# One ring of eight PSUM banks in the narrow attentions, and one weighing burst per four tiles of probabilities in the wide one

## The chip, the cores and the metric

The kernel runs as one program on the 8 NeuronCores of one Trainium2 chip, without exchange between them. Each of the four batch elements has two cores. Both compute all 512 tokens of the first three blocks, and each computes its own 256 tokens from the last block on. The metric is the device time in microseconds (us) of the slowest core.

## The reference

Four blocks run one after the other on `x` of 4 x 512 tokens x 256, in float32. Each has self-attention, cross-attention to 64 context tokens and a feed-forward part, all under layer norms modulated by a condition vector. The attentions of interest:

```python
# blocks 0, 2 and 3: 16 heads of 16 ("narrow"); block 1: 16 heads of 64 ("wide")
scores = jnp.einsum('bhnd,bhmd->bhnm', q, k) * HD ** (-0.5)
p = jax.nn.softmax(scores, axis=-1)
o = jnp.einsum('bhnm,bhmd->bhnd', p, v)
# block 1 rotates q and k first:
q = _rope(q, sq, cq)
k = _rope(k, sk, ck)
```

In block 3, q and k are per-head layer norms of the same normalised rows, and v is those rows themselves.

## The kernel before, in words

Every engine's program is written out by hand, in order, with explicit semaphore waits. An engine works strictly in that order, so an instruction that waits holds back all behind it on that engine.

**Narrow self-attention** (class `Narrow`) serves three places: block 0 and block 2 with 512 queries, 16 steps each (`attend_self`), and block 3 with the core's 256 queries, 8 steps (`attend_own`). The 16 heads form 4 groups `g` of 4 heads, and a head's 16 dimensions lie in a 32-row band, so the four heads of a group use the four row bands of TensorE side by side. A step `s` is one tile of 128 tokens of one group; `blocks` is the number of steps in a group (4, or 2 in block 3), `lag` the same number. Its parts, and who takes part:

- `score(s)`: TensorE makes four banks of 128 queries x 512 keys (L792). VectorE finds each row's maximum (`find_max`, L868, semaphore `maxed`), which frees the bank.
- `turn_max(g)`: once the group's maxima are there, TensorE transposes them (L799) and VectorE subtracts them from the queries (`shift`, L875).
- `score_t(s)`: TensorE makes the scores again, transposed (L811), four banks. ScalarE takes the exponential (L912, semaphore `exped`), which frees the bank.
- `weigh(s)`: TensorE multiplies with the values (L826) into columns of bank 7. For groups 0 to 2 the `blocks` steps run in one burst, called the weighing burst below. For the last group the steps run one at a time. ScalarE copies the bank out (L918, semaphore `o_out`).
- `turn_o(g)`: TensorE transposes the result (L834), and VectorE divides (L882, L885).

TensorE's order in a loop turn is `score(s)`, `turn_max` at a group's end, `score_t(s - lag)`, the weighing burst at a group's end, `turn_o` one turn later. Every bank but bank 7 comes from class `Ring`. It hands out banks 0 to 6 in turn. `take` makes TensorE wait until the item seven takes earlier has left its bank, so the four banks of one step can be held back singly, each by a different item.

**Wide self-attention** (`attend_wide`, block 1) has 64 units `m` (4 query tiles x 16 heads), handled in 32 duos `n`. For a duo, `score(n)` makes two banks (L1954); VectorE finds the maxima (L2079); ScalarE makes exponentials and sums (L2033); VectorE inverts the sums (L2089) and GpSimd scales (L1930). `turn(m)` transposes 4 tiles (L1961), and VectorE copies even units out (L1909), ScalarE odd ones (L2040). `weigh(q, r)` multiplies with the values (L1977): a quad `q` is 4 units, and half `r` takes two of them, 8 matmuls. Turn `j` of TensorE's loop is `score(j)`, `weigh((j-4)//2, j%2)`, `turn` of duo `j-2`. The copies go to `probs_t`, which has 8 slots, and a slot is reused once its half has been weighed (`weighted_lower`, `weighted_upper`).

The rest of the program (context attentions, feed-forwards, norms) isn't touched.

Of the kernel before, what the change touches and what calls it, by code (L numbers as in the profile page):

```python
# [610 lines left out]
class Ring:  # L611
# [3 lines left out]
    SIZE = 7  # L615

    def __init__(self, k, first=0):
        self.k, self.first, self.left, self.bank_of = k, first, [], {}

    def take(self, pe, item, left):  # L620
        n = len(self.left)
        if n >= self.SIZE:
            pe.wait_ge(*self.left[n - self.SIZE])
        return self.hold(item, left)

    def hold(self, item, left):
        self.bank_of[item] = (self.first + len(self.left)) % self.SIZE
        self.left.append(left)
        return self.at(item)
# [98 lines left out]
class Narrow:  # L728
# [51 lines left out]
    def pe(self, pe, beside):  # L780
# [34 lines left out]
        def weigh(s):  # L815
            g, i = self.place(s)
            if i == 0:
                if g:
                    pe.wait_ge(*self.o_out.at(g))
                elif self.values_to_come:  # L820
                    pe.wait_ge(*self.v_ready.at(TILES))
            pe.wait_ge(*self.exped.at(4 * s + 4))
            for tile in range(i * per, (i + 1) * per):
                for a in range(4):
                    n = 4 * g + a
                    last = matmul(k.ps[32 * a:32 * a + 32, 7, 0:self.queries], self.v[:, tile, n, :], self.probs[:, n % 8, tile, 0:self.queries],  # L826
                                  start=tile == 0, stop=tile == TILES - 1)
            last.then_inc(self.summed.sem, 1)

# [71 lines left out]
    def act(self, act, beside):  # L901
# [12 lines left out]
        def out(g):  # L914
            act.wait_ge(*self.summed.at(blocks * (g + 1)))
            if g >= 2:
                act.wait_ge(*self.o_turned.at(g - 1))
            k.nc.scalar.activation(self.o[:, g % 2, 0:self.queries], k.ps[:, 7, 0:self.queries], ACT.Copy).then_inc(self.o_out.sem, 1)  # L918
# [941 lines left out]
def attend_wide(k, front, ahead, late, wq, wk, wv, w_out, norm):  # L1860
# [7 lines left out]
    scores, maxed, exped, turned, inverted, divided, o_in = k.semaphores(  # L1868
        "scores", "maxed", "exped", "probs_turned", "inverse", "divided", "o_in")
    weighted = k.semaphores("weighted_lower", "weighted_upper")  # L1870
# [63 lines left out]
    def on_tensor(pe):  # L1934
# [29 lines left out]
        def weigh(q, r):  # L1964


            b, chunk = q // 2, 2 * r + q % 2
            if q == 0:
                pe.wait_ge(*v_ready.at(2 * TILES))
            if q % 2 == 0 and b >= 2 and r == 0:  # L1970
                pe.wait_ge(*o_in.at(b - 1))
            pe.wait_ge(*copied_at(4 * q + 2 + r))
            for i in range(TILES):
                for j in range(2):
                    m = 4 * q + 2 * j + r
                    h = head_of(m)
                    last = matmul(o_bank(b)[j * WIDE:(j + 1) * WIDE, chunk * P:(chunk + 1) * P], v[:, i, h * WIDE:(h + 1) * WIDE],  # L1977
                                  probs_t[:, m % SLOTS, i, :], start=i == 0, stop=i == TILES - 1)
            last.then_inc(weighted[r].sem, 1)
# [42 lines left out]
    def on_scalar(act):  # L2022
# [13 lines left out]
        def copy(m):  # L2036
            act.wait_ge(*turned.at(m + 1))
            if m >= SLOTS:
                act.wait_ge(*weighted[1].at((m - SLOTS) // 4 + 1))
            copy_turned(lambda dst, src: nc.scalar.activation(dst, src, ACT.Copy), m)  # L2040

        def take_o(b):
# [3 lines left out]
            act.wait_ge(*weighted[1].at(2 * b + 2))  # L2046
# [18 lines left out]
    def on_vector(dve):  # L2065
# [15 lines left out]
        def copy(m):  # L2081
            dve.wait_ge(*turned.at(m + 1))
            if m >= SLOTS:
                dve.wait_ge(*weighted[0].at((m - SLOTS) // 4 + 1))
# [16 lines left out]
    for s, c in ((product, len(units)), (rotated, 4 * len(units)), (joined, 2 * len(units)), (v_product, 2 * TILES), (v_ready, 2 * TILES),  # L2101
                 (rotary_in, 64), (scores, steps), (maxed, steps), (exped, steps), (turned, steps), (copied[0], steps // 2), (copied[1], steps // 2),
                 (weighted[0], quads), (weighted[1], quads), (inverted, steps), (divided, steps), (o_in, banks), (k.late_in, 16 * len(late))):
# [439 lines left out]
```

## Time and profile before

| what | value |
|---|---|
| median of 3 runs | 723.38 us (721.33 to 742.1) |
| profiled execution, its own time | 720.91 us |
| its span, from first to last instruction on the slowest core (core 0) | 719.1 us |
| spans of the 8 cores | 712.1 to 719.1 us |
| TensorE busy in the span | 639.7 us (89%) |
| VectorE, ScalarE, GpSimd busy | 402.3, 298.9, 210.5 us |

The span leaves 1.8 us of the execution's own time outside. Line numbers are those of the kernel before. A fp32 matmul shows as two records. A record's duration is modelled and overlaps its neighbours', so the pace is read from the starts.

### The profile page before, as it was taken

To read this page: it belongs to the slowest core of one execution; us is meant where nothing else is said; L and a number is where in the kernel's file an instruction comes from. 1 tells how busy PE (TensorE), PEld (TensorE's weight loads), DVE (VectorE), ACT (ScalarE), POOL (GpSimd) and SP (SyncE) were. 2 spreads that over 40 slices of the span, in tenths; PEclk is the share of its full clock that TensorE was granted. 3 is DMA by queue.
4 is the path that set the end of the run, shared out by engine and by line. 5 is a ranking of instruction groups with operands and counts; after the bars stand their busy time and mean duration, and the time that the engine had idled before them with its cause. 6 is when DMAs were issued, how large, how long until landed. Compare 5 with 4: busy or idle time off the path is not lost.

```text
span 719.1 us, 10493 instructions; the slowest of 8 cores (712.1 to 719.1 us)
## 1 busy us (share of the span) xinstructions
PE 639.7 (89%) x4034; PEld 402.4 (56%) x4034; DVE 402.3 (56%) x860; ACT 298.9 (42%) x647; POOL 210.5 (29%) x208
## 2 busy tenths in 40 slices
PE   4899986799998999999897999899987899798698
PEld 2454434378643666668636877444434487454367
DVE  5386635962564676653258263776726836653722
ACT  1355553453015666660104243265543555354331
POOL 5300002440484666651263161700003421000310
PEclk9999999999999999999799999999999999798999
DMA  7330004250199100005870051110003000200400
GB/s 146 95 86 1 1 1 120 64 180 5 30 128 198 47 1 3 1 2 134 226 114 3 1 155 50 45 56 1 1 1 124 1 1 16 69 1 1 176 1 15
DMA packets 32049, 41.35 MB, mean 58 GB/s; under 512 B 3520, under 2 KB 25344, under 8 KB 32000
## 3 DMA queue, kind: packets, MB, share of 16 engines
q1 hardware_dynamic: 32000, 40.69, 23.4%
q8 instruction: 32, 0.52, 0.3%
q14 instruction: 17, 0.14, 0.1%
HBM read 33.08 MB, written 0.26 MB: 46 GB/s over the span
## 4 chain that ended last, share of the span: by engine, by line
PE 75%; DVE 14%; ACT 6%; issue 3%; POOL 1%; DMA 1%; SPq 0%; DVEq 0%; ACTq 0%; POOLq 0%
PE ps L811 7%; PE ps L792 7%; PE ps L1368 6%; PE ps L826 5%; PE ps L1376 5%; PE ps L1977 5%; PE ps L1961 4%; PE ps L1954 4%; PE ps L1992 4%; DVE work L1186 2%; PE ps L2212 2%; DVE stack L868 2%; DVE small L1180 2%; PE ps L2261 2%; PE ps L1417 2%
## 5 line engine op out<-in xcount | busy, mean ns | idle before, releaser
L868 DVE TENSOR_REDUCE stack<-ps 128x1 f32<-128x512 f32 x160 | 99.7, 682 | 40.3 <-PE ps L792 39.6
L398 POOL TENSOR_TENSOR small<-small,power 128x1 f32<-128x1 f32 x40 | 23.4, 588 | 320.0 <-DVE small L377 316.3
L912 ACT ACTIVATE work<-ps 128x512 f32<-128x512 f32 x160 | 82.6, 602 | 60.6 <-PE ps L811 60.6
L1930 POOL TENSOR_TENSOR work<-work,small 128x512 f32<-128x512 f32 x64 | 65.3, 1041 | 39.4 <-DVE small L2089 39.4
L811 PE MATMUL ps<-stack 32*128 32x512 f32 (+1 forms) x384 | 71.4, 578 | 5.5 <-DVE stack L875 4.7
L792 PE MATMUL ps<-stack 32*128 32x512 f32 x320 | 70.6, 668 | 2.8 <-DVE stack L1109 2.1
L416 ACT ACTIVATE hT<-ps,shift,scale 128x128 f32<-128x128 f32 x80 | 31.2, 455 | 71.9 <-PE ps L406 71.8
L2079 DVE TENSOR_REDUCE small<-ps 128x1 f32<-128x512 f32 x64 | 41.2, 685 | 30.9 <-PE ps L1954 30.6
L2033 ACT ACTIVATE work<-ps,small 128x512 f32<-128x512 f32 x64 | 43.4, 684 | 32.6 <-DVE small L2079 32.6
L358 DVE TENSOR_TENSOR x<-ps,x 128x256 f32<-128x256 f32 x36 | 15.2, 422 | 69.6 <-PE ps L1376 37.2
L811 PEld LDWEIGHTS ps<-stack 32*128 32x128 f32 x384 | 34.2, 200 | 25.9 <-issue 6.9
L1368 PE MATMUL ps<-hT,w 128*128 128x256 f32 x192 | 43.6, 380 | 2.5 <-ACT hT L416 2.5
L1376 PE MATMUL ps<-w,work 128*128 128x256 f32 x192 | 43.4, 381 | 1.8 <-ACT work L1382 1.8
L1205 POOL TENSOR_TENSOR work<-work,small 128x512 f32<-128x512 f32 x28 | 29.0, 1043 | 53.0 <-DVE small L1192 53.0
L792 PEld LDWEIGHTS ps<-stack 32*128 32x128 f32 x320 | 27.9, 192 | 28.6 <-issue 13.8
L826 PE MATMUL ps<-work,values 128*32 128x512 f32 (+1 forms) x384 | 40.0, 547 | 2.9 <-ACT work L912 2.7
L1977 PEld LDWEIGHTS ps<-work,values 128*64 128x64 f32 x512 | 27.4, 136 | 23.2 <-ACT work L2040 9.9
L1368 PEld LDWEIGHTS ps<-hT,w 128*128 128x128 f32 x192 | 35.8, 190 | 7.9 <-issue 3.4
L1376 PEld LDWEIGHTS ps<-w,work 128*128 128x128 f32 x192 | 35.9, 190 | 7.6 <-ACT work L1382 1.9
L1954 PE MATMUL ps<-stack 64*128 64x512 f32 x128 | 35.9, 639 | 1.4 <-ACT work L2033 1.4
L1961 PE MATMUL ps<-ident,work 128*128 128x128 f32 x256 | 35.1, 280 | 1.4 <-DVE work L1909 1.4
L1977 PE MATMUL ps<-work,values 128*64 128x128 f32 x512 | 34.8, 279 | 1.3 <-DVE work L1909 1.3
(206 smaller groups left out, 1082.9 us busy)
## 6 DMA issues: line engine op xcount, KB each, us to landing
stack<-work SPq DMA_DIRECT2D x16, 256.0 KB, 10.4
w<-in_L_w SPq DMA_DIRECT2D x3, 1024.0 KB
stack<-in_mods SPq DMA_DIRECT2D x1, 2304.0 KB, 14.6
stack<-in_mods SPq DMA_DIRECT2D x2, 1024.0 KB, 13.1
w<-in_L_W SPq DMA_DIRECT2D x2, 1024.0 KB, 8.5
w<-in_L_ff_w SPq DMA_DIRECT2D x2, 1024.0 KB, 6.9
stack<-work SPq DMA_DIRECT2D x16, 128.0 KB, 4.2
w<-in_L_W_fc SPq DMA_DIRECT2D x2, 1024.0 KB, 7.6
```

What stands on the lines that cost most here:

```text
L792: matmul(bank, self.q[rows, g, i * P:(i + 1) * P], self.keys[rows, g, :], start=True, stop=True, tile_position=(32 * a, 0)).then_inc(self. ...
L811: last = matmul(bank[:, n * self.queries:(n + 1) * self.queries], self.keys[rows, g, tile * P:(tile + 1) * P], self.q_less_max[rows, g % 2 ...
L826: last = matmul(k.ps[32 * a:32 * a + 32, 7, 0:self.queries], self.v[:, tile, n, :], self.probs[:, n % 8, tile, 0:self.queries], start=tile ...
L868: vector.tensor_reduce(self.less_max[:, g % 2, i, at:at + 1], ring.at(("score", s, a)), axis=AX.X, op=ALU.max, negate=True).then_inc(self. ...
L912: k.nc.scalar.activation(self.probs[:, n % 8, i * per:(i + 1) * per, 0:self.queries], src, ACT.Exp, scale=NARROW ** -0.5).then_inc(self.ex ...
L1368: last = k.nc.tensor.matmul(k.ps[:, self.up_banks[n % 4], 0:OWN], k.weight(self.up)[:, c, m * P:(m + 1) * P], k.hT[:, c, half * OWN:(half ...
L1376: last = k.nc.tensor.matmul(self.bank(t), self.hidden[:, m, t * P:(t + 1) * P], k.weight(self.down)[:, m, :], start=m == 0, stop=m == FC - 1)
L1930: nc.gpsimd.tensor_tensor(probs[:, m % SLOTS, :], probs[:, m % SLOTS, :], inverse[:, m:m + 1].broadcast_to([P, T]), ALU.mult).then_inc(div ...
L1954: matmul(k.ps[:, (2 * n + r) % 4, :], q_st[half, slot, i * P:(i + 1) * P], k_st[half, slot, :], start=True, stop=True).then_inc(scores.sem, 1)
L1961: last = nc.tensor.transpose(k.ps[:, 4 + m % 2, i * P:(i + 1) * P], probs[:, m % SLOTS, i * P:(i + 1) * P], k.ident)
L1977: last = matmul(o_bank(b)[j * WIDE:(j + 1) * WIDE, chunk * P:(chunk + 1) * P], v[:, i, h * WIDE:(h + 1) * WIDE], probs_t[:, m % SLOTS, i, ...
L2033: nc.scalar.activation(probs[:, m % SLOTS, :], k.ps[:, m % 4, :], ACT.Exp, bias=less_max[:, m % 4:m % 4 + 1], accum_out=sums[:, m:m + 1]). ...
```

## The change

It has two parts that are independent of each other.

**Ring.** It holds all eight banks, as a queue. `take` pops the bank at the head, waits for what that bank was last given away for, and appends it with a new release. The weighed values get a bank by `keep` at the first step of a group's weighing and hand it back by `give_back` after the last; its release is ScalarE's copy `o_out`. So groups 0 to 2 hold a bank for the length of one burst, and the last group from turn `steps + 1` to the end. Bank 7 is no longer set aside.

**Wide attention.** `weigh(q)` does the 16 matmuls of a quad in one burst, in odd loop turns only (`j >= 5`), one turn later than the lower half stood. It waits for both copies, and one semaphore `weighted` replaces two.

```diff
-    SIZE = 7
     def __init__(self, k, first=0):
-        self.k, self.first, self.left, self.bank_of = k, first, [], {}
+        self.k, self.bank_of = k, {}
+        self.queue = [((first + n) % 8, None) for n in range(8)]
     def take(self, pe, item, left):
-        n = len(self.left)
-        if n >= self.SIZE:
-            pe.wait_ge(*self.left[n - self.SIZE])
-        return self.hold(item, left)
+        self.keep(pe, item)
+        return self.give_back(item, left)
+    def keep(self, pe, item):
+        if self.queue[0][1]:
+            pe.wait_ge(*self.queue[0][1])
+        self.bank_of[item] = self.queue.pop(0)[0]
+        return self.at(item)
+    def give_back(self, item, left):
+        self.queue.append((self.bank_of[item], left))
+        return self.at(item)
...
         def weigh(s):
             g, i = self.place(s)
             if i == 0:
-                if g:
-                    pe.wait_ge(*self.o_out.at(g))
-                elif self.values_to_come:
+                ring.keep(pe, ("weighed", g))
+                if g == 0 and self.values_to_come:
                     pe.wait_ge(*self.v_ready.at(TILES))
...
-                    last = matmul(k.ps[32 * a:32 * a + 32, 7, 0:self.queries], ...
+                    last = matmul(ring.at(("weighed", g))[32 * a:32 * a + 32, 0:self.queries], ...
             last.then_inc(self.summed.sem, 1)
+            if i == blocks - 1:
+                ring.give_back(("weighed", g), self.o_out.at(g + 1))
...
-        def weigh(q, r):
-            b, chunk = q // 2, 2 * r + q % 2
+        def weigh(q):
+            b = q // 2
...
-            pe.wait_ge(*copied_at(4 * q + 2 + r))
+            for m in range(4 * q + 2, 4 * q + 4):
+                pe.wait_ge(*copied_at(m))
+            for r in range(2):
+                chunk = 2 * r + q % 2
...
-            last.then_inc(weighted[r].sem, 1)
+            last.then_inc(weighted.sem, 1)
...
-            if 4 <= j:
-                weigh((j - 4) // 2, j % 2)
+            if j >= 5 and j % 2 == 1:
+                weigh((j - 5) // 2)
```

TensorE in block 0, just after the weighing burst of group 0: the last three and then the fourth bank of `score_t(5)`, `turn_o(0)`, `score(10)`. Before:

```order
L811 MATMUL ps<-stack 128x512 [waits exped] x3
L811 MATMUL ps<-stack 128x512 [waits maxed]
L834 MATMUL ps<-ident,values 128x128 [waits o_out,maxed]
L834 MATMUL ps<-ident,values 128x128 x3
L792 MATMUL ps<-stack 128x512 [waits maxed] x2
```

and with the change (the same functions stand 7 or 8 lines lower, so L811 is now L818 and L834 is L842):

```order
L818 MATMUL ps<-stack 128x512 [waits exped] x3
L818 MATMUL ps<-stack 128x512 [waits o_out]
L842 MATMUL ps<-ident,values 128x128 [waits o_out,maxed]
L842 MATMUL ps<-ident,values 128x128 x3
L799 MATMUL ps<-stack 128x512 [waits maxed] x3
```

The order is the same. The fourth transposed bank waited for a maximum, and now waits for ScalarE's copy of the weighed values, since it gets their bank.

TensorE in block 0 before the next weighing burst: `turn_max(2)`, `score_t(8)`, the start of the burst. Before:

```order
L799 MATMUL ps<-ident,stack 128x128 x3
L811 MATMUL ps<-stack 128x512 [waits exped,q_shifted]
L811 MATMUL ps<-stack 128x512 [waits exped]
L811 MATMUL ps<-stack 128x512 [waits maxed] x2
L826 MATMUL ps<-work,values 32x512 [waits exped,o_out]
```

and with the change:

```order
L806 MATMUL ps<-ident,stack 128x128 x3
L818 MATMUL ps<-stack 128x512 [waits exped,q_shifted]
L818 MATMUL ps<-stack 128x512 [waits exped] x2
L818 MATMUL ps<-stack 128x512 [waits maxed]
L832 MATMUL ps<-work,values 32x512 [waits exped,maxed]
```

By the queue's count the fourth bank of `score_t(8)` waited for the second maximum of step 12 and now waits for the first; that second maximum now stands before the burst.

TensorE in the wide attention, two turns of the loop (a row with "x7" or "x15" is the rest of a burst). Before:

```order
L1954 MATMUL ps<-stack 128x512 [waits exped]
L1954 MATMUL ps<-stack 128x512
L1977 MATMUL ps<-work,values 64x128 [waits turned_in_dve]
L1977 MATMUL ps<-work,values 64x128 x7
L1961 MATMUL ps<-ident,work 128x128 [waits turned_in_dve,divided]
L1961 MATMUL ps<-ident,work 128x128 x3
L1961 MATMUL ps<-ident,work 128x128 [waits turned_in_act,divided]
L1961 MATMUL ps<-ident,work 128x128 x3
L1954 MATMUL ps<-stack 128x512 [waits exped]
L1954 MATMUL ps<-stack 128x512
L1977 MATMUL ps<-work,values 64x128 [waits turned_in_act]
L1977 MATMUL ps<-work,values 64x128 x7
```

and with the change:

```order
L1961 MATMUL ps<-stack 128x512 [waits exped]
L1961 MATMUL ps<-stack 128x512
L1986 MATMUL ps<-work,values 64x128 [waits turned_in_act,turned_in_dve,v_ready]
L1986 MATMUL ps<-work,values 64x128 x15
L1968 MATMUL ps<-ident,work 128x128 [waits turned_in_dve,divided]
L1968 MATMUL ps<-ident,work 128x128 x3
L1968 MATMUL ps<-ident,work 128x128 [waits turned_in_act,divided]
L1968 MATMUL ps<-ident,work 128x128 x3
L1961 MATMUL ps<-stack 128x512 [waits exped]
L1961 MATMUL ps<-stack 128x512
L1968 MATMUL ps<-ident,work 128x128 [waits turned_in_dve,divided]
L1968 MATMUL ps<-ident,work 128x128 x3
```

(L1954 is now L1961, L1961 is L1968, L1977 is L1986; the piece shown is the first quad.) Every second turn has no weighing, and the other has it all at once.

## Rows read from the trace of the kernel before

**Rows 1.** Spans and mean granted TensorE clock of two cores.

```profile
core 0: 719.1 us, clock 0.976
core 1: 712.1 us, clock 0.983
```

**Rows 2.** The page: the chain that ended last, shares of the span by engine.

```profile
PE 75%; DVE 14%; ACT 6%; issue 3%; POOL 1%; DMA 1%; SPq 0%; DVEq 0%; ACTq 0%; POOLq 0%
```

**Rows 3.** Stretches: length, busy PE, PEld, DVE, ACT, POOL; granted clock, DMA share, GB/s.

```profile
58.65:76.10 17.45, 16.67 (x105) 7.38 (x105) 11.30 (x20) 8.79 (x18) 0.00 (x0) 1.00 0.00 1
...
234.00:318.00 84.00, 84.00 (x759) 54.38 (x758) 57.43 (x136) 55.18 (x142) 55.43 (x55) 1.00 0.03 10
...
624.30:634.40 10.10, 9.53 (x70) 7.24 (x71) 7.12 (x12) 4.65 (x10) 0.00 (x0) 0.72 0.00 1
```

**Rows 4.** Timeline of TensorE, block 0: start, duration, form, count, idle before and releaser.

```profile
62.22 1.14 PE L792 MATMUL ps<-stack 32*128 32x512 f32 x8
63.18 2.06 PE L811 MATMUL ps<-stack 32*128 32x512 f32 x8
65.17 0.66 PE L834 MATMUL ps<-ident,values 128*128 128x128 f32 x4
...
74.45 1.72 PE L811 MATMUL ps<-stack 32*128 32x512 f32 x8 [0.78 <-DVE stack L875]
...
76.10 3.64 PE L826 MATMUL ps<-work,values 128*32 128x512 f32 x32
```

**Rows 5.** Timeline of VectorE in the same stretch.

```profile
63.38 2.48 DVE L868 TENSOR_REDUCE stack<-ps 128x1 f32<-128x512 f32 x4 [4.64 <-PE ps L792]
...
66.92 4.99 DVE L868 TENSOR_REDUCE stack<-ps 128x1 f32<-128x512 f32 x8 [0.33 <-PE ps L792]
72.05 0.69 DVE L868 TENSOR_REDUCE stack<-ps 128x1 f32<-128x512 f32 x1
```

**Rows 6.** Timeline of TensorE at the third weighing burst of block 0.

```profile
90.96 1.14 PE L811 MATMUL ps<-stack 32*128 32x512 f32 x8 [0.83 <-issue]
92.03 3.64 PE L826 MATMUL ps<-work,values 128*32 128x512 f32 x32
```

**Rows 7.** Timeline of ScalarE after the first burst of block 0: the copy-out.

```profile
62.35 0.60 ACT L918 ACTIVATE values<-ps 128x512 f32<-128x512 f32 x1 [2.13 <-PE ps L826]
```

**Rows 8.** Timelines at the start of block 0: VectorE's last maxima of group 0, `turn_max(0)`.

```profile
39.36 2.47 DVE L868 TENSOR_REDUCE stack<-ps 128x1 f32<-128x512 f32 x4
...
42.24 0.66 PE L799 MATMUL ps<-ident,stack 128*128 128x128 f32 x4
```

**Rows 9.** Timeline of TensorE in the wide attention: a middle turn, and the end.

```profile
262.99 1.13 PE L1954 MATMUL ps<-stack 64*128 64x512 f32 x4
264.05 1.09 PE L1977 MATMUL ps<-work,values 128*64 128x128 f32 x16
265.08 1.09 PE L1961 MATMUL ps<-ident,work 128*128 128x128 f32 x8
266.10 1.13 PE L1954 MATMUL ps<-stack 64*128 64x512 f32 x4
...
323.93 1.97 PE L1977 MATMUL ps<-work,values 128*64 128x128 f32 x32 [0.35 <-DVE work L1909]
325.83 0.48 PE L1984 MATMUL ps<-w,work 128*128 128x256 f32 x1
```

**Rows 10.** Wide attention: GpSimd in a middle turn, ScalarE's last copy.

```profile
262.82 2.04 POOL L1930 TENSOR_TENSOR work<-work,small 128x512 f32<-128x512 f32 x2 [1.06 <-DVE small L2089]
...
323.62 0.60 ACT L2040 ACTIVATE work<-ps 128x512 f32<-128x512 f32 x1 [1.45 <-PE ps L1961]
```

**Rows 11.** Timelines in block 3: VectorE in its first half, TensorE at the second burst.

```profile
628.16 2.48 DVE L868 TENSOR_REDUCE stack<-ps 128x1 f32<-128x512 f32 x4 [2.08 <-PE ps L792]
...
641.95 1.72 PE L811 MATMUL ps<-stack 32*128 32x256 f32 x16 [0.52 <-DVE stack L875]
643.60 1.72 PE L826 MATMUL ps<-work,values 128*32 128x256 f32 x28
```

More of the change, by code:

```diff
@@ L825, in weigh @@
                     n = 4 * g + a
-                    last = matmul(k.ps[32 * a:32 * a + 32, 7, 0:self.queries], self.v[:, tile, n, :], self.probs[:, n % 8, tile, 0:self.queries],
+                    last = matmul(ring.at(("weighed", g))[32 * a:32 * a + 32, 0:self.queries], self.v[:, tile, n, :], self.probs[:, n % 8, tile, 0:self.queries],
                                   start=tile == 0, stop=tile == TILES - 1)
             last.then_inc(self.summed.sem, 1)
+            if i == blocks - 1:
+                ring.give_back(("weighed", g), self.o_out.at(g + 1))
         def turn_o(g):
@@ L917, in out @@
                 act.wait_ge(*self.o_turned.at(g - 1))
-            k.nc.scalar.activation(self.o[:, g % 2, 0:self.queries], k.ps[:, 7, 0:self.queries], ACT.Copy).then_inc(self.o_out.sem, 1)
+            k.nc.scalar.activation(self.o[:, g % 2, 0:self.queries], ring.at(("weighed", g))[:, 0:self.queries], ACT.Copy).then_inc(self.o_out.sem, 1)
         for s in range(self.steps + self.lag + 1):
@@ L1867, in attend_wide @@
         "product", "rotated", "joined", "v_product", "v_ready", "rotary_loaded")
-    scores, maxed, exped, turned, inverted, divided, o_in = k.semaphores(
-        "scores", "maxed", "exped", "probs_turned", "inverse", "divided", "o_in")
-    weighted = k.semaphores("weighted_lower", "weighted_upper")
+    scores, maxed, exped, turned, weighted, inverted, divided, o_in = k.semaphores(
+        "scores", "maxed", "exped", "probs_turned", "weighted", "inverse", "divided", "o_in")
     copied = k.semaphores("turned_in_dve", "turned_in_act")
@@ L2045, in take_o @@
                     act.wait_ge(*stack_in[p].at(16 * DMAS))
-            act.wait_ge(*weighted[1].at(2 * b + 2))
+            act.wait_ge(*weighted.at(2 * b + 2))
             i, half = divmod(b, per_tile)
@@ L2102, in attend_wide @@
                  (rotary_in, 64), (scores, steps), (maxed, steps), (exped, steps), (turned, steps), (copied[0], steps // 2), (copied[1], steps // 2),
-                 (weighted[0], quads), (weighted[1], quads), (inverted, steps), (divided, steps), (o_in, banks), (k.late_in, 16 * len(late))):
+                 (weighted, quads), (inverted, steps), (divided, steps), (o_in, banks), (k.late_in, 16 * len(late))):
         s.passed(c)
```

23 lines of the change are left out of this document (11 added, 12 removed).

## The prediction

> **What bounds the kernel now.** I read the spans and clocks first [rows 1]. Two cores with the same program differ by 7.0 us and by 0.007 in mean clock, so part of any core's time is how often TensorE ran at its lower level. Then the page's chain of work that ended last [rows 2]: 75% of the span is TensorE's, 14% VectorE's. So TensorE's order sets the time, and the question is where it works at less than its pace. Then the stretches [rows 3]. In the wide attention TensorE is busy for all of 84.00 us, VectorE and ScalarE for two thirds: TensorE alone is the bound there. In the narrow one, 16.67 us of 17.45 us look busy, but a record's duration hides waits, so the starts must be read.
>
> In the narrow attention the starts tell two prices [rows 4, 6]. Four banks of `score_t` that can all start together take 92.03 - 90.96 = 1.07 us until the weighing burst follows. At 74.45 the same four banks take 76.10 - 74.45 = 1.65 us. The fourth had to wait for its bank, ran alone behind the other three, and cost **0.58 us**. VectorE's rows show the second price [rows 5]. Four maxima take 2.48 us, or 0.60 us from start to start. Between the first four and the next eight it waits 0.33 us for TensorE, and the eight take 4.99 us, where 2.48 + 4 x 0.60 = 4.88: another 0.11 us. VectorE sets the pace through three of a group's four steps, since each bank of `score` waits for a maximum seven takes back. So these 0.44 us are time of the whole.
>
> **The ring, one group of block 0** (turns 9 to 12 of 512 queries). I walk it with the starts above, zero at 62.22. `score(9)` has its four banks; VectorE starts at 1.16, and a bank is free about 0.73 after its maximum starts (0.68 for one, which is 2.48 - 3 x 0.60, and 0.05 for the signal).
> - Before, the fourth bank of `score_t(5)` waits seven takes back, for the first maximum of `score(9)`: 1.89. It takes 1.05 alone, and `turn_o` starts at 2.95 [rows 4]. With eight takes it gets the bank of the weighed values, given back to ScalarE's copy, which ended at 62.95, or 0.73 [rows 7]. The four banks start at 0.96 together and are through at 2.02.
> - `turn_o` then waits for the first maximum, 1.89, and starts at about 2.0. `score(10)` follows 0.59 later at 2.6 and is ready 1.16 later, 3.8. VectorE ends its first four at 3.64, divides until 4.34 (0.70) and goes straight on: the 0.33 us are gone.
> - From there every bank of `score` waits for the maximum of the same place one step earlier, which leaves VectorE always one bank in hand: the 0.11 us are gone.
> - The last bank of `score(12)` waits for the last maximum of step 11, before as now, so `turn_max` moves with VectorE, by **0.44**. Its transposes, the subtraction and the 0.78 us idle before 74.45 stay.
> - `score_t(8)`: its fourth bank waited for the second maximum of step 12, found after `shift`. Now it waits for the first, found before it (at 72.05 [rows 5]). The four start together: **0.58**. The burst itself then waits for the second maximum, which is there about 0.5 us before those four banks are through; nothing.
>
> So a middle group gives 1.02 us. The third group has no fourth bank that waits [rows 6], only the 0.44. The first group has the 0.58 and, by VectorE's rows of that part, only 0.10 of gaps on the path. The start gives a little more. `turn_max(0)` stands at 42.24 behind `score(4)`, while VectorE had the last maximum it needs at 39.36 + 2.47 = 41.83, so it could start at 41.89 [rows 8]. Two steps before it each had one late bank (0.33 and 0.60), which goes with the eighth, so it becomes VectorE-bound: 0.35. A stage is 0.35 + 0.10 + 0.58 + 1.02 + 0.44 = **2.5 us**, and block 2 repeats block 0's times to 0.05 us: 5.0 us for both. While the last group's values hold their bank the ring has seven left, as before, so the end gives nothing.
>
> **Block 3** (256 queries). The fourth `score_t` bank waits before both bursts: 643.60 - 641.95 = 1.65 again [rows 11], so 2 x 0.58. In its first half VectorE waits 2.08 us for a TensorE that runs partly at the lower of its two clock levels (mean 0.72 [rows 3]) and carries another late bank. That is worth between 0 and 0.6; I take 0.4, as most of the 2.08 is TensorE's own slowness. Sum **1.5 us**.
>
> **The wide attention.** A turn takes 266.10 - 262.99 = 3.11 us, of which 1.06 scores, 1.03 the eight weighing matmuls and 1.02 transposes [rows 9], with no wait between. At the end two halves happen to stand in a row and take 325.83 - 323.93 = 1.90 us, not 2.06: changing from one kind of work to the next costs about 0.15, and a joined burst saves it once. In the new order transposes follow scores directly; that pair isn't in these rows, and I take the 1.06 that scores cost before a weighing burst (between 1.0 and 1.2). So two turns take 6.06 for 6.22, over 14 quads 2.1 us. The last two quads lose. The last burst needs both copies, the later of which is ScalarE's, 323.62 to 324.22 [rows 10], where the first half started at 323.93 on VectorE's: 0.3 later. The joined burst of the last but one wins 0.15 and the 0.44 us of waiting before it become a like wait before the transposes. Net **2.0 us** (1.3 to 2.3). What moves beside it has room: copies for an 8-slot buffer wait for a burst that ended a score and two transposes earlier; after a turn without weighing the next transposes stand 1.06 us behind the last, while copies end 0.7 us after their tile is complete; GpSimd is busy 2.04 in 3.11 us and done 3.3 us before its tiles are turned. TensorE and VectorE would have to slip by 0.3 us for a wait to show.
>
> **A rule against the ring's part.** The trace shows that the kernel had all eight banks in use, but bank 7 for only about 4.3 us of 17.45 (burst from 58.65, copy to 62.95), and seven for the rest. The Trainium skill, "Perfetto Trace Analysis", section Matmul Optimizations, asks only that all 8 PSUM banks are used. Taken as a count that rule was met before and after, and the ring would give nothing. I hold with the rows, where single banks are late, but it is a rival.
>
> **Sum.** 5.0 + 1.5 + 2.0 = 8.5 us, all on TensorE's path, and no transfer is waited for behind these stages, so the end moves by as much. Against the profiled execution's own time: 720.91 - 8.5 = 712.4. Its time is 1 us under the mean of itself and the two lower runs (721.33, 723.38), so runs should centre at about 713.4; I say **713**, 1.4% below the median. From the bounds: late banks alone (6 x 0.58) with 1.3 for wide give 4.8, and all gaps at their longest with 2.3 give 9.6. A measurement of this kernel can tell about 2%, 14.5 us, from no change.
>
> **Rivals.**
> - *The eighth bank gives nothing* because the holder of the bank changes but not what is late: the fourth bank of `score_t(5)` now waits for ScalarE's copy. For it: a new wait on an engine that works in order. Against: the copy is there 0.23 us before TensorE comes to it (62.95 against 63.18), and ScalarE waits 2.13 us before it. Only the wide part is left: 721.9 - 2.0 = 720. Chance 0.08.
> - *Part of it*: VectorE's gaps close but open again elsewhere, as its 16 maxima of 0.60 us still wait for a burst of 3.6 us to end (the 4.64 us idle [rows 5] stay), so only the late banks and half of the wide part count: 3.5 + 1.0, and 721.9 - 4.5 = 717.4. Chance 0.20.
> - *Slower*: the clock. In block 3 TensorE ran at 0.72 of full in [rows 3], the 1.2 GHz level for part of it, after VectorE had left it waiting. If the wide attention, 97 us that are all TensorE, fell to that level where two pairs of scores and transposes now stand without a weighing burst between, each us of its work would take 2. The 8.5 us are lost when 8.5 us of its work run at the lower level; at 23 us it is 2% slower, and a third of the stage gives 713 + 32 = 745. Against: 84.00 us there at 1.00, and the end of the stage, without scores, at 1.00 as well; TensorE has even less idle time than before. Chance 0.03.
> - *Faster by over 2%*: core 1 needed 7.0 us less than core 0 at a higher mean clock. Were the slowest core as lucky as that: 713 - 7 = 706. All eight would have to be. Chance 0.06.
> - My forecast, 710 to 717: 0.63.
>
> The range leaves out the slower case and half of the lucky one: 708 to 720. Chances: faster by over 2% 0.06, within 2% 0.92, slower 0.02.
>
> **What the profile after would show.** In block 0 the four `score_t` banks before each burst in 1.07 us, none in 1.65; from one burst to the next 16.4 us, not 17.45; VectorE with nine maxima in a row after the division. In the wide attention bursts of 32 records with 1.90 to the next start, two turns in 6.06. I'd be wrong if a wait for `o_out` showed up before `score_t`, if scores to transposes cost over 1.2 us, or if TensorE's clock fell in the wide stage.

## The result and the profile after

The changed kernel took **0.9884** of the time before, 95% interval 0.9846 to 0.9923: some 8.4 us of 722. Its profiled execution took 714.45 us, where I had 713. The median of its four timed runs is 723.05 us (714.2, 714.45, 731.65, 733.2), outside the range of 708 to 720; the kernel before has 730.74 us beside it (721.33, 723.38, 738.1, 742.1). In the two longer runs of the changed kernel two cores of one die show a mean granted clock of 0.93, where the other cores show 0.97 to 0.98, and the ratio leaves such runs out. A fifth execution took 713.33 us. The span of the slowest core went from 719.1 to 712.7 us, the mean of the eight spans from 716.4 to 708.9 us.

The chain that ended last, shares by engine, answers to [rows 2]: what TensorE gave up, VectorE has taken.

```profile
PE 72%; DVE 17%; ACT 6%; issue 3%; POOL 1%; DMA 1%; SPq 0%; DVEq 0%; ACTq 0%; POOLq 0%
```

TensorE of core 1 in block 0, from the first weighing burst to the second (start, duration, form, count, idle before and releaser). It answers to [rows 4].

```profile
56.45 1.14 PE L818 MATMUL ps<-stack 32*128 32x512 f32 x8 [0.78 <-DVE stack L883]
57.53 3.64 PE L832 MATMUL ps<-work,values 128*32 128x512 f32 x32
61.10 1.14 PE L799 MATMUL ps<-stack 32*128 32x512 f32 x8
62.06 1.04 PE L818 MATMUL ps<-stack 32*128 32x512 f32 x8
63.03 0.65 PE L842 MATMUL ps<-ident,values 128*128 128x128 f32 x4
...
72.69 1.14 PE L818 MATMUL ps<-stack 32*128 32x512 f32 x8 [0.78 <-DVE stack L883]
73.76 2.78 PE L832 MATMUL ps<-work,values 128*32 128x512 f32 x24
```

Both late banks are gone. The four `score_t` banks before a burst take 57.53 - 56.45 = 1.08 us, not 1.65, and those behind `score(9)` hold TensorE 63.03 - 62.06 = 0.97 us, not 1.99. Burst to burst is 16.23 us, not 17.45. VectorE beside it, answering to [rows 5], has its nine maxima in a row:

```profile
62.26 2.48 DVE L876 TENSOR_REDUCE stack<-ps 128x1 f32<-128x512 f32 x4 [4.06 <-PE ps L799]
64.66 0.25 DVE L890 RECIPROCAL small<-ps 128x16 f32<-128x16 f32 x1
64.94 0.42 DVE L893 TENSOR_TENSOR values<-ps,small 128x256 f32<-128x256 f32 x1
65.28 5.46 DVE L876 TENSOR_REDUCE stack<-ps 128x1 f32<-128x512 f32 x9
```

ScalarE's copy-out, on which the ring now hangs, answers to [rows 7]. It starts 3.70 us behind the burst's start, as before, and no `score_t` waits for it.

```profile
61.23 0.60 ACT L926 ACTIVATE values<-ps 128x512 f32<-128x512 f32 x1 [1.56 <-PE ps L832]
```

The wide attention on core 0, a middle pair of turns and then the last two quads, answers to [rows 9].

```profile
260.70 1.09 PE L1968 MATMUL ps<-ident,work 128*128 128x128 f32 x8
261.73 1.13 PE L1961 MATMUL ps<-stack 64*128 64x512 f32 x4
262.79 1.09 PE L1968 MATMUL ps<-ident,work 128*128 128x128 f32 x8
263.81 1.13 PE L1961 MATMUL ps<-stack 64*128 64x512 f32 x4
264.87 1.97 PE L1986 MATMUL ps<-work,values 128*64 128x128 f32 x32
266.76 1.09 PE L1968 MATMUL ps<-ident,work 128*128 128x128 f32 x8
...
316.79 1.07 PE L1968 MATMUL ps<-ident,work 128*128 128x128 f32 x8 [0.44 <-DVE work L1916]
317.79 1.97 PE L1986 MATMUL ps<-work,values 128*64 128x128 f32 x32
319.69 1.09 PE L1968 MATMUL ps<-ident,work 128*128 128x128 f32 x8
321.56 1.97 PE L1986 MATMUL ps<-work,values 128*64 128x128 f32 x32 [0.78 <-ACT work L2049]
```

A burst holds TensorE 1.89 us, scores to transposes is 262.79 - 261.73 = 1.06, and two turns take 266.76 - 260.70 = 6.06. At the end the last burst waits 0.78 us for ScalarE's copy, and the 0.44 us of waiting stand before the transposes.

In block 3 something new stands. Core 2 of the kernel before:

```profile
646.12 0.44 PE L834 MATMUL ps<-ident,values 128*128 128x128 f32 x2
646.95 0.41 PE L799 MATMUL ps<-ident,stack 128*128 128x128 f32 x2 [0.39 <-DVE stack L868]
647.19 1.42 PE L674 MATMUL ps<-ctxT,w 128*128 128x64 f32 x8
648.55 1.17 PE L811 MATMUL ps<-stack 32*128 32x256 f32 x16
```

Core 2 of the changed kernel at the same place, the last `turn_max`:

```profile
636.73 0.44 PE L842 MATMUL ps<-ident,values 128*128 128x128 f32 x2
638.47 0.41 PE L806 MATMUL ps<-ident,stack 128*128 128x128 f32 x2 [1.30 <-DVE stack L876]
638.72 1.48 PE L681 MATMUL ps<-ctxT,w 128*128 128x64 f32 x8
640.13 2.11 PE L818 MATMUL ps<-stack 32*128 32x256 f32 x16
642.17 2.50 PE L832 MATMUL ps<-work,values 128*32 128x256 f32 x32
```

TensorE gets there earlier and waits 1.30 us for VectorE's last maximum, not 0.39. Behind it the same 16 matmuls of `score_t` take 2.11 us, not 1.17. The windows of that core say why (length, busy PE, PEld, DVE, ACT, POOL, granted clock, DMA share, GB/s): the clock fell to its 1.2 GHz level, 0.5 of full, for part of 638 to 646. I call such a piece a clock stretch.

```profile
634.00:638.00 4.00, 3.17 (x42) 1.64 (x34) 2.16 (x4) 2.58 (x7) 0.00 (x0) 1.00 0.00 0
638.00:642.00 4.00, 3.53 (x26) 2.65 (x26) 1.15 (x4) 1.28 (x4) 0.00 (x0) 0.74 0.02 4
642.00:646.00 4.00, 4.00 (x48) 2.36 (x46) 0.27 (x1) 2.45 (x5) 0.00 (x0) 0.83 0.00 0
```

The kernel before has a clock stretch at this place too, on two of its eight cores (0 and 4), and there the wait is 0.39 us. Its core 0, the slowest:

```profile
649.26 0.41 PE L799 MATMUL ps<-ident,stack 128*128 128x128 f32 x2 [0.39 <-DVE stack L868]
...
651.18 2.11 PE L811 MATMUL ps<-stack 32*128 32x256 f32 x16
```

From first to last burst these two cores take 28.62 us and the other six 25.47. In the changed kernel seven cores take about 26.5 and one 24.91. So the change made the clock stretch more frequent and shorter; it did not make it new.

To compare many runs I cut every core's TensorE timeline at fixed places: the first scores, the first weighing burst and the first output projection of blocks 0 and 2, the wide attention's first score and its output projection, and in block 3 the first scores, the first and the last burst, and the final stage. Away from clock stretches these lengths agree from core to core within 0.02 us, better than any total. The rows of block 0 and of the wide attention, and the shorter rows of block 2, give cores without a clock stretch there. "Median" and "mean" are those of the eight cores, clock stretches included.

| stretch | before | after | forecast gain | measured |
|---|---|---|---|---|
| block 0, scores to first burst | 28.85 | 27.82 | 1.03 | 1.03 |
| block 0, first burst to projection | 53.32 | 51.46 | 1.46 | 1.86 |
| wide attention | 103.63 | 101.74 | 2.0 | 1.89 |
| block 2, scores to first burst | 28.85 | 27.82 | 1.03 | 1.03 |
| block 2, first burst to projection | 51.98 | 50.12 | 1.46 | 1.86 |
| block 2's first to block 3's first scores, median | 160.35 | 157.43 | 2.5 | 2.92 |
| block 3, scores to final stage, median | 75.84 | 76.63 | 1.5 | -0.79 |
| block 3, scores to final stage, mean | 76.89 | 76.62 | 1.5 | 0.27 |

The last two rows have opposite signs: the median follows what most cores have, and the mean also holds the few cores of the kernel before with long clock stretches.

### The profile page after: what moved, and what is told of

Same layout as the page of the kernel before. It is cut to its first block, busy times and chain, and to the rows that moved or that the text cites. A ratio compares the mean times of both kernels' runs of the same rounds, so it can differ in the third digit from the quotient of the medians.

```text
span 712.7 us, 10502 instructions; the slowest of 8 cores (706.4 to 712.7 us)
## 1 busy us (share of the span) xinstructions
PE 631.4 (89%) x4034; PEld 398.6 (56%) x4034; DVE 400.5 (56%) x860; ACT 299.8 (42%) x647; POOL 210.9 (30%) x208
## 4 chain that ended last, share of the span: by engine, by line
PE 72%; DVE 17%; ACT 6%; issue 3%; POOL 1%; DMA 1%; SPq 0%; DVEq 0%; ACTq 0%; POOLq 0%
PE ps L799 6%; PE ps L1376 6%; PE ps L818 5%; PE ps L832 5%; DVE stack L876 5%; PE ps L1384 5%; PE ps L1986 4%; PE ps L1968 4%; PE ps L1961 4%; PE ps L2001 4%; DVE work L1194 2%; PE ps L2221 2%; DVE small L1188 2%; PE ps L2270 2%; PE ps L1425 2%
## 5 line engine op out<-in xcount | busy, mean ns | idle before, releaser
L799 PE MATMUL ps<-stack 32*128 32x512 f32 x320 | 75.5, 663 | 2.9 <-DVE stack L1117 2.1
L818 PE MATMUL ps<-stack 32*128 32x512 f32 (+1 forms) x384 | 61.9, 586 | 5.5 <-DVE stack L883 4.7
L799 PEld LDWEIGHTS ps<-stack 32*128 32x128 f32 x320 | 31.4, 194 | 30.7 <-DVE stack L876 14.2
L818 PEld LDWEIGHTS ps<-stack 32*128 32x128 f32 x384 | 28.4, 200 | 20.1 <-issue 7.2
L1968 PEld LDWEIGHTS ps<-ident,work 128*128 128x128 f32 x256 | 27.4, 140 | 17.5 <-issue 11.5
L1961 PE MATMUL ps<-stack 64*128 64x512 f32 x128 | 35.9, 639 | 1.4 <-ACT work L2042 1.4
L1968 PE MATMUL ps<-ident,work 128*128 128x128 f32 x256 | 35.0, 279 | 2.3 <-DVE work L1916 2.3
L1390 ACT ACTIVATE work<-ps,vec 128x256 f32<-128x256 f32 x48 | 22.7, 474 | 29.2 <-PE ps L1376 29.2
```

What stands on the lines that cost most here:

```text
L799: matmul(bank, self.q[rows, g, i * P:(i + 1) * P], self.keys[rows, g, :], start=True, stop=True, tile_position=(32 * a, 0)).then_inc(self. ...
L818: last = matmul(bank[:, n * self.queries:(n + 1) * self.queries], self.keys[rows, g, tile * P:(tile + 1) * P], self.q_less_max[rows, g % 2 ...
L1961: matmul(k.ps[:, (2 * n + r) % 4, :], q_st[half, slot, i * P:(i + 1) * P], k_st[half, slot, :], start=True, stop=True).then_inc(scores.sem, 1)
L1968: last = nc.tensor.transpose(k.ps[:, 4 + m % 2, i * P:(i + 1) * P], probs[:, m % SLOTS, i * P:(i + 1) * P], k.ident)
```

## The experiments

**Ring alone**: the queue of eight banks, `weigh` and the copy-out of the narrow attention as changed, and the wide attention's `weigh(q, r)` in two halves as before.

> The ring of eight alone, with the wide attention as it was before. Theory (late banks and VectorE's gaps, each with a price): in the undisturbed cores block 0 goes from 28.85 to 27.8 us between the first scores and the first weighing burst, and from 53.3 to 51.5 us from there to the output projection, the same again in block 2, and about 1.1 us in block 3; 6.9 us in all, ratio about 0.990. The wide attention stays at 103.6 us. Rival (the two parts meet, and the saving belongs mostly to the wide part or to the clock): less than 4 us, with the two narrow stretches changed by under 1 us each.

Measured: 27.82 and 51.46 in block 0, 27.82 and 50.12 in block 2, wide attention 103.63. Block 3's first to last burst took about 26.5 us on six cores, 24.91 on two, so the clock stretch there comes with the ring and not with the wide part. Its profiled run took 718.27 us; there is no ratio of whole times, so the expected 0.990 was not tested. By the stages the ring's gain is its own. The 1.1 us that I expected in block 3 do not show in its median (77.38 us from scores to final stage, 75.84 before).

**Wide part alone**: the kernel before with the joined burst.

> The joined weighing bursts of the wide attention alone, with the ring of seven and bank 7 set aside. Theory: the wide attention takes 101.7 us instead of 103.6 on every core, every other stage as before; 1.9 us in all, ratio about 0.997, which the timed runs can hardly tell from 1. Rival (a saving in one stage is given back in the next, by a transfer that is then waited for): the stretch from the end of the wide attention to block 2's first scores grows from 129.9 us by as much.

Measured: wide attention 101.74; all else as before (28.85, 53.33, 51.99; block 3 25.47 between bursts). The projections behind it took 128.5 to 130.2 us, in the kernel before 128.7 to 130.1: the 1.89 us are not given back there. By the stages the two parts add up; here too there is no ratio of whole times.

**Late bank back**: the changed kernel, in which the fourth `score_t` bank before the first two bursts of a stage again waits for the second maximum.

```diff
             for a in range(4):
                 rows = slice(32 * a, 32 * a + 32)
+                if a == 3 and s + self.lag < self.steps and self.weighed_after(s + self.lag) is not None:
+                    pe.wait_ge(*self.maxed.at(4 * (s + self.lag) + 2))
```

> The changed kernel, but the fourth bank of score_t before the first two weighing bursts of each narrow stage waits again for the second maximum of that turn's scores, as it did with seven banks. Theory (the two prices are separate): each of these bursts comes 0.58 us later than with the change, and VectorE's gaps stay closed, so from one burst to the next in block 0 it is 16.2 us still (both ends move), 16.8 less 0.6, and the first burst stands 28.4 us after the first scores instead of 27.8; two such waits in each of three stages, 3.5 us in all. Rival (VectorE paces the stage anyway, so TensorE's late bank is hidden behind it): under 1 us in all.

Measured: 28.40 and 52.04 in block 0, 28.40 and 50.71 in block 2, where no clock stretch lies in them: 0.58 more each. Core 5 shows the pair of rows of [rows 4] again, 56.95 - 55.30 = 1.65:

```profile
55.30 1.72 PE L820 MATMUL ps<-stack 32*128 32x512 f32 x8 [0.78 <-DVE stack L885]
56.95 3.64 PE L834 MATMUL ps<-work,values 128*32 128x512 f32 x32
```

Behind the first burst only the second one has such a bank, since the third never had one [rows 6], so 0.58 is all that could come back there. In block 3 first to last burst is 25.46 us on the one core without a clock stretch, 0.55 more, and 27.03 on the others. That VectorE paced the stage anyway, the rival, is refuted: four times 0.58 in blocks 0 and 2 is already 2.3 us.

**Seven banks, shared**: the new queue and hand-out, but with bank 7 left empty.

```diff
-        self.queue = [((first + n) % 8, None) for n in range(8)]
+        self.queue = [((first + n) % 7, None) for n in range(7)]
```

> The queue that hands out a bank where one comes back, as in the change, but over seven banks that the weighed values share, so that the eighth stands empty; the wide attention as before the change. It tells whether the gain is the queue's new order or the eighth bank. My theory: it is the bank. While a group's values hold theirs, six are left for the rest, and between bursts seven, so the late banks of the kernel before all come back: first scores to first burst of block 0 in 28.85 us (27.82 with eight), first burst to projection 53.3 (51.46 with eight), the fourth bank of score_t late by 0.58 again. The whole like the kernel before. Rival: the order of hand-out is what counts, and the two stretches stand near 27.8 and 51.5 with seven banks as well.

Measured: 28.85, 53.48, wide 103.63, 28.85, 52.15, 25.47; profiled run 721.2 us. All of the gain is gone, and block 0 is even 0.16 us longer than in the kernel before. It is the eighth bank, not the order of hand-out. VectorE's waits of [rows 5] are back too, the 0.33 us with them:

```profile
62.85 2.48 DVE L876 TENSOR_REDUCE stack<-ps 128x1 f32<-128x512 f32 x4 [4.64 <-PE ps L799]
65.34 0.26 DVE L890 RECIPROCAL small<-ps 128x16 f32<-128x16 f32 x1
65.64 0.42 DVE L893 TENSOR_TENSOR values<-ps,small 128x256 f32<-128x256 f32 x1
66.40 4.98 DVE L876 TENSOR_REDUCE stack<-ps 128x1 f32<-128x512 f32 x8 [0.33 <-PE ps L799]
```

**Six banks** in the ring of the kernel before (`SIZE = 6`).

> The kernel before with a ring of six banks in place of seven, bank 7 for the weighed values as before. It doubles the suspected cost from the other side. My theory: a bank's price rises as they get fewer, since now two banks of a step are late, and score for a later step waits sooner for a maximum. Walking the same starts gives first scores to first burst of block 0 about +2.4 us (28.85 to 31.2), first burst to projection +3.0 (53.3 to 56.3), the same in block 2, and about 2.4 in block 3: 13 us in all, 1.8% over the kernel before. Rival: a step from seven to six costs as much as the step from eight to seven gave (1.03 and 1.86), so 5.8 for blocks 0 and 2 and 7 in all.

Measured: ratio 1.0248 (1.0217 to 1.028). First scores to first burst 31.14, 2.29 more. From first burst to projection block 2 took 55.15 us on the one core without a clock stretch, 3.2 more, and 56.8 to 58.5 on the others; in block 0 it took 58.12 at best, with one clock stretch in it. Core 3 from 80 to 90 us:

```profile
80.00:90.00 10.00, 10.00 (x58) 3.10 (x56) 2.48 (x4) 4.35 (x9) 0.00 (x0) 0.83 0.01 2
```

A mean of 0.83 over 10 us between levels 1 and 0.5 is 3.4 us at the lower one, 1.7 us lost; without them 56.5 on that core, where I had 56.3. So the walk by starts also sizes the next bank down: it costs more than twice what the eighth gains (5.5 us against 2.9 in a stage). The bursts' four `score_t` banks take 61.23 - 58.99 = 2.24 us there. I put what went beyond 1.8% down to the clock stretches, which the walk doesn't know: the mean granted clock of its cores is 0.963 to 0.974, that of the kernel before 0.973 to 0.983. No run separates it.

```profile
58.99 2.31 PE L811 MATMUL ps<-stack 32*128 32x512 f32 x8 [0.78 <-DVE stack L875]
61.23 3.64 PE L826 MATMUL ps<-work,values 128*32 128x512 f32 x32
```

**The changed kernel again**, beside the ring alone, the wide part alone and the late bank back.

> The changed kernel once more, beside the others on the same chip. Theory: ratio to the kernel before about 0.988, stage lengths as in its first profile: 27.8 and 51.5 us in block 0, 101.7 us in the wide attention. On the clock: if the new stretches at TensorE's lower level in the weighing bursts of block 2 (five of eight cores in the first profile) come from the changed order, they stand in the same place again; if they are chance, they stand elsewhere.

Measured: where no clock stretch lies, every length of blocks 0 and 2 and of the wide attention again to 0.02 us. Block 3's first to last burst took 26.5 us on seven of eight cores, 24.91 on one; block 2's early clock stretch stood in the same place on three cores, and in none of the 24 cores profiled with seven banks (the kernel before, the wide part alone, seven banks shared). So it comes with the changed order, and not on every core. There is no ratio of whole times here.

**Fill at a group's start**: two added matmuls in the first `score_t` of each group.

```diff
-            if i == 0:
-                pe.wait_ge(*self.shifted.at(g + 1))
             for a in range(4):
                 rows = slice(32 * a, 32 * a + 32)
                 bank = ring.take(pe, ("score_t", s, a), self.exped.at(4 * s + a + 1))
+                if i == 0 and a == 0:
+                    k.keep_clock(ring.bank_of[("score_t", s, a)], 2)
+                    pe.wait_ge(*self.shifted.at(g + 1))
```

> The changed kernel with two added matmuls (128x512, about 0.2 us each, results thrown away) in the bank that the first score_t of a group is about to write, while TensorE waits 0.78 us for shift. In the changed kernel TensorE's granted clock fell to 0.5 for 3 to 4 us at about 476 us on three to five of eight cores, in block 2's first weighing bursts, where the kernel before never had it. Theory A: the idle time before that burst brings it, and with the wait partly filled the stretch is gone: block 2's first scores to first burst 27.82 on all cores and first burst to projection 50.12 on all. Theory B: it falls by chance or by the work before it, and two to five cores show it again, at 28.4 to 28.8 and 51.1. By either the two matmuls lengthen nothing, since they end before the wait does (if they don't, the stage from first burst to projection grows by about 0.1 a group).

Measured: scores to first burst of block 2 28.13 on all eight cores, and from there 50.66 on all. So the clock stretch at 476 us is gone everywhere, as theory A said. But the time isn't won, and that the added matmuls would lengthen nothing was wrong. In block 2 they cost 0.31 us up to the first burst and 0.54 behind it; with the fill in groups 1 and 2 alone (the run with both fills) both are gone. And the next part, from block 2's projection to block 3's scores, takes 79.0 us, not the 77.84 of cores whose stretch came early. From block 2's first to block 3's first scores the median is 157.83, against 157.43 unfilled. In block 3 TensorE still waited 1.30 us before the last `turn_max` on all eight cores, and the clock fell behind it on only four; on core 3 `score_t` took 1.17 us. This run also has added matmuls just ahead of that `score_t`, so it doesn't tell why.

**Fill at block 3's last `turn_max`.**

```diff
             bank = ring.take(pe, ("max", g), self.shifted.at(g + 1))
+            if blocks == 2 and g == GROUPS - 1:
+                k.keep_clock(ring.bank_of[("max", g)], 5)
             pe.wait_ge(*self.maxed.at(4 * blocks * (g + 1)))
```

> The changed kernel with five added matmuls (128x512, about 0.2 us each, results thrown away) ahead of block 3's last turn_max, in the bank that turn_max is about to write, while TensorE waits 1.30 us for VectorE's last maximum. In the changed kernel the granted clock falls to 0.5 about 1.5 us behind that wait on seven of eight cores, and first to last burst of block 3 takes 26.5 us there, but 24.91 on the eighth core, where it doesn't fall. Theory A: the 1.30 us of waiting bring it; filled, all cores show 24.9, and the kernel is 1.6 us shorter than the changed one (about 712.8, ratio to the kernel before 0.986). Theory B: what brings it is the work there (small transposes and the 64-column matmuls of the context) or all of block 3's waits together, so that filling one changes nothing: 26.5 on most cores again. Theory C: the stretch moves to the next wait (0.7 us before the last bursts), and the time is won in one place and lost in another: 25 to 26.5.

Measured: first to last burst 24.85 us on all eight cores. Core 2, timeline and then windows:

```profile
637.61 1.25 PE L159 MATMUL ps<-identb 128*128 128x512 bf16 x5
638.80 0.44 PE L808 MATMUL ps<-ident,stack 128*128 128x128 f32 x2
639.08 1.42 PE L681 MATMUL ps<-ctxT,w 128*128 128x64 f32 x8
640.43 1.17 PE L820 MATMUL ps<-stack 32*128 32x256 f32 x16
```

```profile
638.00:642.00 4.00, 4.00 (x41) 2.62 (x43) 1.58 (x5) 2.06 (x6) 0.00 (x0) 1.00 0.01 4
642.00:646.00 4.00, 4.00 (x54) 2.66 (x50) 1.47 (x3) 1.99 (x5) 0.00 (x0) 1.00 0.00 0
```

The waiting is filled, the clock stays at 1.00, and `score_t` takes 1.17 us again. Theory B is refuted: the work is the same, and without the idle time the clock holds. Of theory A this shows that the idle 1.30 us are needed for the clock stretch in this kernel, but not that they are enough, since one core had the same wait without it. Theory C held for none of the 1.6 us up to the last burst and for some of it behind. From block 3's scores to the final stage the cores take 74.7 to 75.2 us, median 75.09 and mean 75.06, against a median of 76.63 and a mean of 76.62 in the first profile of the changed kernel, and 75.84 and 76.89 before. The whole gave 0.9883 (0.9851 to 0.9915), its best runs 712.92 and 713.62 us: not to be told from the changed kernel's 0.9884.

**Both fills**, the first only in groups 1 and 2 of blocks 0 and 2, and the changed kernel beside it.

> The changed kernel with both fills, each only where TensorE waits: five added matmuls ahead of block 3's last turn_max, and two in the first score_t of groups 1 and 2 of blocks 0 and 2 (results thrown away). From the runs with one fill each: first scores to first burst 27.82 in blocks 0 and 2 (the fill of a group whose score_t waits for nothing cost 0.3 to 0.5 and is gone), first burst to projection 51.46 and 50.12 on all cores, first to last burst of block 3 24.85 on all. Theory: what is left of the lower clock level in these stages was brought by TensorE's waits, and the slowest core is about 2 us below the changed kernel's, ratio to the kernel before about 0.985. Rival: the fills only move the stretches on, to the projections behind the narrow attention, and the whole stands within 1 us of the changed kernel.

> The changed kernel again, beside the filled one on the same chip. Both theories: ratio to the kernel before 0.985 to 0.992; first to last burst of block 3 26.5 on most cores, and the stretch at the lower level in block 2's first weighing bursts on some cores only. By the theory it is some 2 us over the filled kernel, by the rival within 1 us.

Measured: scores to first burst 27.82 on all cores in both blocks, first to last burst of block 3 24.94 on all. But in block 2 a clock stretch stood at about 536 us on five cores, and its first burst to projection took 51.8 there. The unfilled kernel beside it has the same 51.8 on four cores and the early clock stretch on three more. From block 2's to block 3's first scores the mean is 158.2 us with the fills and 158.0 without: the rival, in this place. The medians were 736.8 us for it, 739.7 for the changed kernel and 745.7 for the one before; every run of the three was above 736 us here. The changed kernel's ratio was 0.9912 (0.9888 to 0.9936); for the filled one there is no interval, so that it beats the changed kernel was not shown. In the changed kernel the clock stretch behind block 3's wait stood on only three of eight cores this time, though all eight waited 1.30 us. Block 3, scores to final stage, had a mean of 75.05 us without the fill and 74.87 with it, so beside each other the fill won 0.2 us.

Over all profiles the wait and the clock stretch go together like this:

| wait before block 3's last `turn_max` | runs | cores with the clock stretch |
|---|---|---|
| 0.39 us | kernel before, wide part alone, seven banks shared | 2, 0, 1 of 8 |
| 1.30 us | changed kernel three times, ring alone, late bank back | 7, 7, 3, 6, 7 of 8 |
| filled | fill in block 3, both fills | 0, 0 of 8 |

## Where the prediction held and where it failed

**The step that failed** is in the sum: "its time is 1 us under the mean of itself and the two lower runs, so runs should centre at about 713.4". Three executions do stand at 713.3 to 714.5, within 1.5 us of my 713. But I took the centre from the three lowest values of before and set aside its 742.1 as no part of it, while the number asked for was a median over all runs. Two of the four stood 17 to 19 us above the other two, and the median, 723.05, fell into the empty middle between 714.45 and 731.65. The kernel before splits in the same way, so this isn't the change's doing; the range of 708 to 720 had no room for it. Chance has a part: with the fifth execution, 713.33, counted in, the median would be 714.45.

**The term that was mis-sized: block 3**, 1.5 us by forecast, -0.8 by the medians of the cores (75.84 to 76.63) and 0.3 by their means (76.89 to 76.62). Both late banks went nearly as priced (scores to first burst 18.30 to 17.74 on core 2; first to last burst 25.47 to 24.91 where no clock stretch lies in it, 0.56 each, where I had 0.58). What I hadn't asked is what is late next: TensorE comes sooner to `turn_max`, VectorE doesn't, and the wait grows from 0.39 to 1.30 us. With it the lower clock level came more often: 26.48 - 24.91 = 1.57 us on seven of eight cores, where before it was 28.62 - 25.47 = 3.15 us on two. I had read the lower clock in block 3's first half (0.72) and asked nothing of it behind the waits that the change would lengthen. The clock rival named another place, the wide attention, and another cause, a change in the kind of work, so it wasn't right either. The fill shows the size from the other side: without that idle time block 3 gains 75.84 - 75.09 = 0.75 us by the medians and 76.89 - 75.06 = 1.83 by the means. Why the same wait is followed by the lower level on seven cores in two profiles and on three in another stays open. The 0.4 that I gave to its first half is in none of the rows.

**Blocks 0 and 2**: 2.9 us each, where I had 2.5. The start was met to 0.01 (1.03). A middle group gives 17.45 - 16.23 = 1.22, not 1.02, and the third 0.64, not 0.44. The 0.58 stands, confirmed by putting it back. The other 0.44 was 0.33 + 0.11 of VectorE's waits. From the first of the four maxima to the end of the twelfth it needed 71.91 - 63.38 = 8.53 us, and now 65.28 + 7 x 0.60 + 0.68 - 62.26 = 7.9. Between the end of the fourth and the start of the fifth, by the seven-bank run's rows, 66.40 - 65.33 = 1.07 us became 65.28 - 64.74 = 0.54. That is 0.53, not 0.33: I had counted the wait behind the division, but left the division at 0.70 with the small waits before and in it.

**The clock stretches in block 2** cost nothing. Before, each core had at least one between block 2's scores and block 3's, seven of them at 545 to 554 us; after, on five of eight cores it stands at 475 to 486, in the first weighing burst, and the later one is gone. Core 2, before and then after:

```profile
476.00:480.00 4.00, 3.83 (x25) 1.87 (x18) 2.88 (x6) 2.44 (x5) 0.00 (x0) 1.00 0.00 0
544.00:548.00 4.00, 3.10 (x9) 2.35 (x8) 0.00 (x0) 0.81 (x2) 1.03 (x1) 0.66 0.68 143
```

```profile
476.00:480.00 4.00, 4.00 (x24) 0.78 (x24) 1.49 (x3) 2.06 (x4) 0.00 (x0) 0.57 0.00 0
544.00:548.00 4.00, 3.01 (x10) 1.13 (x10) 3.86 (x9) 1.66 (x3) 1.04 (x1) 1.00 0.00 0
```

From scores to scores the gain is 2.92 us by the medians, the 1.03 + 1.86 = 2.89 of the parts. Whoever compared the way to the first burst alone would read 28.85 - 28.48 = 0.37 us on core 2, where 1.03 stands on cores without an early clock stretch.

**The wide attention**: 1.89 us for 2.0 forecast, in range. The cadence of 6.06 and the 1.06 between scores and transposes came as written. The end lost slightly more: the last burst waits 0.78 us.

**The rivals.** *The eighth bank gives nothing*: refuted by the ring alone. The rule of the Trainium skill ("Perfetto Trace Analysis", Matmul Optimizations) is that all 8 banks be used. Taken as a count the traces disagree with it: with seven shared banks in use the first burst to projection took 53.48 us, with eight of which one is set aside 53.32, and with all eight shared 51.46. What counted here is how long each is held. *Part of it*: refuted; VectorE's gaps closed and none opened in blocks 0 and 2. *Slower by the clock in the wide attention*: its granted clock didn't fall, as 101.74 us on all eight cores of the profile say. *A lucky clock*: no run was at 706.

Where no clock stretch lies the change gives 1.03 + 1.86 + 1.89 + 1.03 + 1.86 = 7.7 us up to block 3. Block 3 takes back 0.8 by the medians, 6.9 in all, or adds 0.3 by the means, 8.0 in all. The slowest core's span says 6.4, the mean of the eight spans 7.5, the ratio 8.4. Which part of the differences is what isn't settled: the clock stretches fall differently on each core and run, most of them worth about 1.6 us.

## What to carry to other kernels

Price a PSUM bank by who waits for it, not by whether it is used: walk one group by its starts with one bank more and one fewer, which was right here to 0.4 us on either side. When a stall goes on the engine that bounds, ask at every later meeting with another engine how long it will now wait, and where that wait exceeds what it was, read the granted clock behind it, on all cores and in more than one run. Compare pieces that hold the same number of clock stretches, or the mean over cores as well as the median. Take the forecast of a median from all runs shown, the high ones too.

## What the hardware showed that I had not expected

- A wait of TensorE of 1.30 us, where 0.39 us had stood, was followed 1.4 to 2.1 us later by the 1.2 GHz level for 3 to 4 us on 30 of 40 cores in five profiles. With 0.39 us it was 3 of 24 cores, and there the level lasted about 7 us and cost 3.15 to 3.18 us. Five added matmuls of 128x512 (1.25 us together) in the wait kept 2.4 GHz on all 16 cores of two profiles. So the wait makes the lower level likely and alone does not decide it. It cost 1.57 us where it fell.
- In block 2 the change brought a clock stretch at about 476 us (five, three and three of eight cores in three profiles; never with seven banks), and matmuls added in the waits took it away on all 16 cores of two profiles. From block 2's to block 3's first scores nothing was won by that, since nearly every core has a clock stretch somewhere in this part, filled or not.
- A fourth row-tile bank that comes late costs 0.58 us, where four that start together cost 1.07; two late ones, with six banks, cost 2.24 for the four.
